# First two gate weight blocks cast to bf16 in DRAM during the projections, and the bias additions moved ahead of them

## The chip, the cores and the metric

The program runs on the 8 cores of one Trainium2 chip, each core on its own batch element, with the weights the same for all. The time is the device time of the slowest core, in microseconds. Cores 0 to 3 form one die, 4 to 7 the other.

## What is computed

One "macaron" layer on x (2048 tokens of 2048 channels for each core):

```
x = x + 0.5 * ffn(layernorm(x))          # ffn: rounded activations times sign-like weights
left  = gelu(ln(x) @ Wl + bl)            # 2048 -> 2560
conv  = causal_conv4(ln(x) @ Wr + br)    # depthwise, 4 taps
r, i  = sigmoid(conv @ Wa + ba), sigmoid(conv @ Wi + bi)     # the gates, 2560 -> 2560 each
a     = exp(-8 * softplus(-lam) * r)
h_t   = a_t * h_(t-1) + sqrt(1 - a_t^2) * (i_t * conv_t)     # scan over the tokens
x = x + (left * h) @ Wo + bo
x = x + 0.5 * ffn(layernorm(x))
```

## The kernel before

Everything is written by hand: each engine has a program of its own, and semaphores tie them. TensorE goes through five stages: the first ffn (L835), the projections (L949, L997), the gates (L1010, then L1077), the output product with Wo (L1092), and the second ffn (L884). The large products are done by Winograd's scheme with seven products P1 to P7 in place of eight, so the weight blocks have to be added to each other on VectorE before they are used.

The projections run in 19 periods n = 0 to 18, each one pair of 128-column output blocks. Periods 8 to 17 make the right branch, and there VectorE and ScalarE also convolve. In each period GpSimd issues, once P2 of the period is done, the loads of the weights that are used two periods later: `wv` (L657), `w21` and `w22` (L660, L663, named w in the views), all of them read as f32 and written as bf16, so casts in the DMA. Behind them it issues `add_bo` (L667), a DMA that adds the output bias (`vbo`, broadcast over 128 rows) onto 128 rows of x in DRAM (`s_x1`). `store_sums` and `load_w4` (L702, L696) handle weights of the second ffn in periods 0 to 6. All of these stand in one software queue, q0, and start in the order in which they are issued.

The convolved blocks u do not fit in the on-chip memory. SyncE stores 13 of them (L555, `s_u`) in the other queue, q1, and brings them back (L550) in three groups at the end of the projections: five after P6 of period 18, four after P7 and four after P4. They are waited for by count on `u_in[0]`, `u_in[1]`, `u_in[2]`.

The gates begin with a direct product for block 0 (L1010): `wgt[0]` against the 20 blocks of u in the order U_ORDER. Before block number 7 in that order it waits for `u_in[0]`, before number 12 for `u_in[1]`, before number 16 for `u_in[2]`. VectorE meanwhile makes the differences `tu` (L1834) of the u that have come, and then the sums `gs` of the weights in `wgt[1]`. `load_wy` and `load_wx` (L682, L685) fill `wgt`, block b from `WG[b]` (f32 in DRAM, 128 x 5120) as bf16. Block 0 is loaded in period 17 of GpSimd's loop, after P5 of period 18, block 1 when `u_in[2]` has been reached.

The line of a DMA in the profile is the line of its statement or one beside it: L657 is `wv`, L660 and L663 are `w21` and `w22`, L667 is `add_bo`, L682 and L685 are `wgt`, L754 is the cast of Wo to bf16 in DRAM (`s_wo`), done block by block in the gate stage.

Of the kernel before, what the change touches and what calls it, by code (L numbers as in the profile page):

```python
# [8 lines left out]
BF16 = mybir.dt.bfloat16  # L9
# [130 lines left out]
def pair_done(k, p):  # L140

    return 4 + PAIRS.index((k, p)) + 1
# [91 lines left out]
def declare(nc, M):  # L234
    dt = nc.dram_tensor
    M.xN = dt("xN", [T, D], F32, kind="ExternalInput").ap()
    M.WfT = dt("WfT", [D, D], F32, kind="ExternalInput").ap()
    M.WP = dt("WP", [20, 128, 4096], F32, kind="ExternalInput").ap()
    M.WG = dt("WG", [20, 128, 5120], F32, kind="ExternalInput").ap()
    M.WO = dt("WO", [4, 128, 10240], F32, kind="ExternalInput").ap()  # L240
    M.vec = dt("vec", [128, NVEC], F32, kind="ExternalInput").ap()
    M.vbo = dt("vbo", [1, D], F32, kind="ExternalInput").ap()
    M.OUT = dt("out", [T, D], F32, kind="ExternalOutput").ap()
    M.s_x1 = dt("s_x1", [T, D], F32, kind="ExternalOutput").ap()
    M.s_x2 = dt("s_x2", [T, D], F32, kind="ExternalOutput").ap()
    M.s_left = dt("s_left", [H, T], BF16, kind="ExternalOutput").ap()
    M.s_u = dt("s_u", [SPILLED * 128, T], BF16, kind="ExternalOutput").ap()
    M.s_g = dt("s_g", [H, T], BF16, kind="ExternalOutput").ap()
    M.s_wo = dt("s_wo", [4, 128, 10240], BF16, kind="ExternalOutput").ap()
    M.s_w8 = dt("s_w8", [8, 128, 8192], F8, kind="ExternalOutput").ap()  # L250


def allocate(nc, E_, M, S):
# [82 lines left out]
    def sem(name):  # L336
        return E_(nc.semaphore(name))

    def sems(name, n):
        return [sem("%s%d" % (name, i)) for i in range(n)]  # L340
# [79 lines left out]
    S.g_out = sem("g_out")  # L420
    S.wo_in = sems("wo_in", 3)
    S.wo_cast = sem("wo_cast")
    S.xs_in = sems("xs_in", NXS)
    S.xs_st = sems("xs_st", NXS)
    S.wo_mm = sem("wo_mm")
# [36 lines left out]
def rows(j):  # L462
    return slice(j * 128, (j + 1) * 128)
# [22 lines left out]
def x_count(f, j):  # L486

    s = j % NX[f]
    earlier = len(range(s, NTL, NX[0])) if f == 1 and s < NX[0] else 0
    return 16 * (j // NX[f] + 1 + earlier)  # L490
# [159 lines left out]
def gpsimd_program(po, M, S):  # L650
# [5 lines left out]
    def load_wv(s):  # L656
        po.dma_start(out=M.wv[s % 2][:], in_=M.WP[weight_tile(s)][:, 0:2048]).then_inc(S.wv_in[s % 2], 16)  # L657

    def load_w21(s):
        po.dma_start(out=M.w21[s % 2][:], in_=M.WP[weight_tile(s)][:, 2048:3072]).then_inc(S.wv_in[s % 2], 16)  # L660

    def load_w22(s):
        po.dma_start(out=M.w22[s % 3][:], in_=M.WP[weight_tile(s)][:, 3072:4096]).then_inc(S.w22_in[s % 3], 16)  # L663

    def add_bo(j):
        po.wait_ge(S.x_st[j % NX[0]], x_count(0, j))
        po.dma_start(out=M.s_x1[rows(j), :], in_=M.vbo.to_broadcast([128, D]),  # L667
                     accum_op=ALU.add).then_inc(S.bo_acc, 16)
# [10 lines left out]
    load_wv(0)  # L679

    def load_wy(b):
        po.dma_start(out=M.wgt[b % 2][:, 1280:5120], in_=M.WG[b][:, 1280:5120]).then_inc(S.wg_in[b % 2], 16)  # L682

    def load_wx(b):
        po.dma_start(out=M.wgt[b % 2][:, 0:1280], in_=M.WG[b][:, 0:1280]).then_inc(S.wgx_in[b % 2], 16)  # L685

    def load_w4(c):
        if c == 0:
            po.wait_ge(S.wq_st, 16 * 32)
            po.wait_ge(S.zn_done, NTL)  # L690
            po.wait_ge(S.x_st[0], x_count(0, 15))
            po.wait_ge(S.x_st[1], x_count(0, 11))
        if c >= 2:
            po.wait_ge(S.tw, 4 * (c - 1))
        for i, piece in enumerate((P1, B12, P2, P3)):
            po.dma_start(out=M.w4[c % 2][i][:],  # L696
                         in_=M.s_w8[piece][:, c * 1024:(c + 1) * 1024]).then_inc(S.w4_in[c % 2], 16)

    def store_sums(c):
        po.wait_ge(S.tw, 4 * c + 4)  # L700
        for i, piece in enumerate((P5, P6, P7, P4)):
            po.dma_start(out=M.s_w8[piece][:, c * 1024:(c + 1) * 1024],  # L702
                         in_=M.wt[c % 2][i][:]).then_inc(S.wt_st[c % 2], 16)
# [19 lines left out]
    for n in range(NP):  # L723
        if n + 3 <= NP:
            po.wait_ge(S.pr_mm, pair_done(n, P2))
            po.wait_ge(S.ws, 4 * (n + 1))
            load_wv(n + 3)
            load_w21(n + 3)
            load_w22(n + 3)
        if n >= 3:  # L730
            add_bo(n - 3)
        for c in W_SUMS[n]:
            store_sums(c)
            if c + 2 < 8:
                load_w4(c + 2)
        if n == NP - 2:
            po.wait_ge(S.pr_mm, pair_done(NP - 1, P5))
            load_wy(0)
            load_wx(0)
    po.wait_ge(S.cv_done, KH)  # L740
    po.wait_ge(S.u_in[2], 64)
    load_wy(1)
    load_wx(1)
    for b in range(2, KH):
        po.wait_ge(S.gt_mm, gate_done(b - 2, P2) if b > 2 else 4)
        if b > 2:
            po.wait_ge(S.g_sum, 4 * (b - 2))
        load_wy(b)
        if b > 2:
            po.wait_ge(S.gt_mm, gate_done(b - 2, P4))  # L750
        load_wx(b)
        if b < 18:
            k, o = (b - 2) // 4, (b - 2) % 4 * 2560
            po.dma_start(out=M.s_wo[k][:, o:o + 2560], in_=M.WO[k][:, o:o + 2560]).then_inc(S.wo_cast, 16)  # L754
# [41 lines left out]
    for i in range(4):  # L796
        po.wait_ge(S.wo_ev, i)
        o = (i % 2) * 2560
        po.dma_start(out=M.wo1[i // 2][:, o:o + 2560],
                     in_=M.s_wo[1][:, i * 2560:(i + 1) * 2560]).then_inc(S.wo_in[0], 16)  # L800
    for k, first, apart in ((2, 8, 3), (3, 20, 2)):
        for i in range(4):
            po.wait_ge(S.wo_ev, first + apart * i)
            o = slice(i * 2560, (i + 1) * 2560)
# [1138 lines left out]
def build_nc():  # L1943
    nc = bass.Bass("TRN2", target_bir_lowering=False)
    M, S = Mem(), Sig()
    declare(nc, M)
    with ExitStack() as ctx:
        allocate(nc, ctx.enter_context, M, S)
        blk = ctx.enter_context(nc.Block())

        @blk.sync
        def _(sp):
            sync_program(sp, M, S)

        @blk.gpsimd
        def _(po):
            gpsimd_program(po, M, S)

        @blk.tensor
        def _(pe):  # L1960
            tensor_program(pe, M, S)

        @blk.scalar
        def _(a):
            scalar_program(a, M, S)

        @blk.vector
        def _(v):
            vector_program(v, M, S)

    return nc
# [48 lines left out]
```

## Time and profile before

| | |
|---|---|
| time before, median of 3 runs | 1909.77 us (1907.87 to 1911.85) |
| the profiled execution | 1919.67 us, span of its slowest core (5) 1918.1 us |
| spans of its eight cores | 1899.6 to 1918.1 us |
| TensorE busy on core 5 | 1818.2 us of the span (95%) |
| VectorE, ScalarE, GpSimd busy | 61%, 41%, 10% |
| DMA issued by GpSimd (q0), by SyncE (q1) | 193.48 MB, 101.05 MB |

Busy time of TensorE is the largest, so the idle time in front of its instructions is what a faster kernel would have to take away. All eight cores are in the trace, and what a core waits for differs from core to core. The bytes of the DMA views are those written; a cast from f32 reads twice as much.

### The profile page before, as it was taken

Reading aid. Unit: us, or ns where it says so; the run is one execution under the profiler, and the core shown is the slowest. Engines: PE = TensorE matmul, PEld = TensorE weight load, DVE = VectorE, ACT = ScalarE, POOL = GpSimd, SP = SyncE. Lnnn points to the kernel's source line nnn. Section 1 sums busy time; section 2 is a strip of 40 time slices with the busy share of each in tenths; the row PEclk is TensorE's granted clock in tenths of the full one; section 3 lists DMA queues with packets and bytes.
Section 4 is the critical chain, followed back from the end, with each engine's and each line's share of the span. In section 5 each row is a group of like instructions: output and inputs, shape, how many; then the busy total and the mean of one; then the engine's idle time right before and its main releaser. Section 6 shows DMA issues by size and latency. Waiting matters only on the chain.

```text
span 1918.1 us, 23908 instructions; the slowest of 8 cores (1899.6 to 1918.1 us)
## 1 busy us (share of the span) xinstructions
PE 1818.2 (95%) x8582; PEld 831.4 (43%) x8582; DVE 1166.6 (61%) x1352; ACT 795.5 (41%) x734; POOL 185.1 (10%) x320
## 2 busy tenths in 40 slices
PE   0596999999999999999999999999999999999998
PEld 0243444444444444444444444444444444444443
DVE  6664663444436777767665656656666656675554
ACT  4676775322223333335556565665661000001110
POOL 2000110132211111000000000000001000000000
PEclk9998999999999999999999999999999999999999
DMA  9656654556985665575453645535349678757763
GB/s 292 222 146 174 186 167 110 127 143 147 169 153 103 129 131 119 101 217 114 113 120 87 137 81 109 105 86 118 66 143 331 181 195 231 192 147 264 214 182 121
DMA packets 146245, 296.07 MB, mean 154 GB/s; under 512 B 70416, under 2 KB 74640, under 8 KB 133840
## 3 DMA queue, kind: packets, MB, share of 16 engines
q0 software_dynamic: 40160, 193.48, 42.0%
q1 hardware_dynamic: 105968, 101.05, 18.8%
q8 instruction: 70, 1.15, 0.2%
q14 instruction: 47, 0.39, 0.1%
HBM read 250.97 MB, written 113.25 MB: 190 GB/s over the span
## 4 chain that ended last, share of the span: by engine, by line
PE 88%; DMA 7%; DVE 3%; issue 1%; ACT 1%; POOL 1%; another core or an unknown queue 0%; DVEq 0%; POOLq 0%; ACTq 0%; SPq 0%
PE pp L1077 30%; PE pp L997 22%; PE pp L1092 13%; PE pp L884 10%; PE pp L835 9%; DMA wf<-WfT 3%; PE pp L1010 2%; DMA gatB<-s_g 2%; PE pp L949 1%; DMA xqT<-xq 1%; DVE uacc L1728 1%; DMA s_x<-x 1%; PE pp L904 1%; DMA x<-xN 0%; ACT wq L1238 0%
## 5 line engine op out<-in xcount | busy, mean ns | idle before, releaser
L835 PE MATMUL pp<-wq,xqT 128*128 128x512 fp8e4 x1024 | 229.3, 385 | 11.9 <-DMA xqT<-xq 8.5
L997 PE MATMUL pp<-tz,ws 128*128 128x512 f16 x912 | 203.2, 379 | 0.5 <-DVE pp L1705 0.5
L1077 PE MATMUL pp<-u,wgt 128*128 128x512 bf16 x760 | 170.2, 379 | 0.0
L1077 PE MATMUL pp<-tu,gs 128*128 128x512 bf16 x760 | 170.2, 379 | 0.0
L1077 PE MATMUL pp<-u,gs 128*128 128x512 bf16 x760 | 170.1, 379 | 0.0
L835 PEld LDWEIGHTS pp<-wq,xqT 128*128 128x128 f16 x1024 | 100.7, 99 | 134.1 <-issue 20.6
L1092 PE MATMUL pp<-wo,gatB 128*128 128x512 bf16 x640 | 140.3, 382 | 2.8 <-DMA gatB<-s_g 2.8
L1092 PE MATMUL pp<-wo,gatA 128*128 128x512 bf16 x640 | 138.6, 379 | 0.0
L997 PE MATMUL pp<-z,wv 128*128 128x512 f16 x608 | 137.4, 379 | 0.0
L997 PEld LDWEIGHTS pp<-tz,ws 128*128 128x128 bf16 x912 | 89.2, 98 | 108.4 <-issue 1.0
L1575 DVE SCALAR_TENSOR_TENSOR z<-pp,tok,z 128x1024 f32<-128x1024 f32 (+1 forms) x57 | 72.0, 1264 | 76.8 <-PE pp L884 76.8
L1728 DVE SCALAR_TENSOR_TENSOR uacc<-rin,vecs,uacc 128x2045 f32<-128x2045 f32 (+1 forms) x40 | 93.9, 2348 | 37.8 <-ACT uacc L1318 35.7
L1077 PEld LDWEIGHTS pp<-u,gs 128*128 128x128 bf16 x760 | 74.4, 98 | 89.7
L1077 PEld LDWEIGHTS pp<-u,wgt 128*128 128x128 bf16 x760 | 74.4, 98 | 89.7
L1077 PEld LDWEIGHTS pp<-tu,gs 128*128 128x128 bf16 x760 | 74.0, 98 | 90.3 <-issue 1.5
L884 PE MATMUL pp<-wr,S 128*128 128x512 fp8e4 x512 | 113.1, 379 | 0.0
L1092 PEld LDWEIGHTS pp<-wo,gatB 128*128 128x128 bf16 x640 | 63.0, 98 | 79.8 <-issue 5.5
L1802 DVE TENSOR_TENSOR_SCAN gi<-ga,misc,gi 128x1024 f32<-128x1024 f32 x40 | 93.9, 2348 | 4.0 <-DVE gi L1796 4.0
L1092 PEld LDWEIGHTS pp<-wo,gatA 128*128 128x128 bf16 x640 | 62.6, 98 | 75.5
L1902 DVE TENSOR_TENSOR xs<-pp,xs 128x512 f32<-128x512 f32 x64 | 44.2, 691 | 79.5 <-PE pp L1092 71.4
L997 PEld LDWEIGHTS pp<-z,wv 128*128 128x128 bf16 x608 | 59.5, 98 | 71.7
L1162 ACT ACTIVATE yy<-z,tok,tok 128x2048 f32<-128x2048 f32 x16 | 33.5, 2095 | 134.6 <-DVE xqq L1477 124.9
(175 smaller groups left out, 2500.1 us busy)
## 6 DMA issues: line engine op xcount, KB each, us to landing
wgt<-WG POOLq DMA_DIRECT2D x20, 960.0 KB, 10.4
x<-xN POOLq DMA_DIRECT2D x16, 1024.0 KB, 7.5
wf<-WfT POOLq DMA_DIRECT2D x16, 1024.0 KB, 37.0
s_x<-x POOLq DMA_DIRECT2D x16, 1024.0 KB, 5.7
s_x<-vbo POOLq DMA_DIRECT2D x16, 1024.0 KB, 15.4
xs<-s_x SPq DMA_DIRECT2D x64, 256.0 KB, 5.8
s_x<-xs SPq DMA_DIRECT2D x64, 256.0 KB, 4.0
z<-s_x POOLq DMA_DIRECT2D x16, 1024.0 KB, 6.9
```

The source lines that it names most:

```text
L835: return pe.matmul(p[:, q * 512:(q + 1) * 512], M.xqT[0][j % len(M.xqT[0])][:, c * 128:(c + 1) * 128], M.wqh[h][c][:, q * 512:(q + 1) * 51 ...
L884: mm = pe.matmul(slot[:, q * 512:(q + 1) * 512], left[:, o + c * 128:o + (c + 1) * 128], M.wr[2 * p + c // 4][:, w:w + 512], start=(fresh ...
L904: t = pe.transpose(M.ptr[3][:, c * 128:(c + 1) * 128], M.zn[:, c * 128:(c + 1) * 128], M.ident[:])
L997: mm = pe.matmul(slot[:, q * 512:(q + 1) * 512], left[:, o + c * 128:o + (c + 1) * 128], right[:, m:m + 512], start=(fresh and c == 0), st ...
L1010: mm = pe.matmul(M.pq[m][:, q * 512:(q + 1) * 512], M.wgt[0][:, k:k + 128], M.u[c][:, o:o + 512], start=first, stop=last)
L1077: mm = pe.matmul(slot[:, k:k + 512], left[:, o + c * 128:o + (c + 1) * 128], right, start=(fresh and c == 0), stop=(c == 9), skip_group_ch ...
L1092: mm = pe.matmul(M.pq[wo_slot(n)][:, (n % 2) * 512:(n % 2 + 1) * 512], M.gat[tb // 8][c][:, (tb % 8) * 128:(tb % 8 + 1) * 128], w, start=( ...
L1162: a.activation(out=M.y[1][:], in_=M.x[1][j % NX[1]][:], func=AF.Identity, scale=tok(M, NS2, j), bias=tok(M, NB2, j)).then_inc(S.v_done, 1)
L1575: v.scalar_tensor_tensor(out, slot[:, cols], tok(M, SC2, 2 * n + j), out, ALU.mult, ALU.add).then_inc(S.w_ev, 1)
L1728: then(v.scalar_tensor_tensor(uacc[:, d:], rin[:, 0:T - d], vcol(VCW, 20 * (3 - d) + b), uacc[:, d:], ALU.mult, ALU.add))
L1802: v.tensor_tensor_scan(M.gi[kh][:], M.ga[:], M.gi[kh][:], misc(M, HL if kh else ZERO), ALU.mult, ALU.add).then_inc(S.g_scan, 1)
L1902: v.tensor_tensor(M.xs[n % NXS][:], M.pq[wo_slot(n)][:, (n % 2) * 512:(n % 2 + 1) * 512], M.xs[n % NXS][:], ALU.add).then_inc(S.wo_ev, 1)
```

## The change

Three edits, all in GpSimd's program. The addition of the bias is no longer one tile a period in periods 3 to 18, but one a period in 3 to 8 and two a period in 9 to 13, so that all 16 have been issued by period 13. In periods 9 to 12 a cast of half a gate block goes from `WG` to a new bf16 tensor `s_wg` in DRAM behind them. The loads of gate blocks 0 and 1 read `s_wg`, with nothing to cast, and GpSimd waits for the four casts before the first of them.

```
+    M.s_wg = dt("s_wg", [2, 128, 5120], BF16, kind="ExternalOutput").ap()
...
     def load_wy(b):
-        po.dma_start(out=M.wgt[b % 2][:, 1280:5120], in_=M.WG[b][:, 1280:5120]).then_inc(S.wg_in[b % 2], 16)
+        src = M.s_wg if b < 2 else M.WG
+        po.dma_start(out=M.wgt[b % 2][:, 1280:5120], in_=src[b][:, 1280:5120]).then_inc(S.wg_in[b % 2], 16)
...
-        if n >= 3:
-            add_bo(n - 3)
+        for j in ((n - 3,) if 3 <= n < 9 else (2 * n - 12, 2 * n - 11) if 9 <= n < 14 else ()):
+            add_bo(j)
...
+        if 9 <= n < 13:
+            b, o = (n - 9) // 2, (n - 9) % 2 * 2560
+            po.dma_start(out=M.s_wg[b][:, o:o + 2560], in_=M.WG[b][:, o:o + 2560]).then_inc(S.wg_cast, 16)
         if n == NP - 2:
+            po.wait_ge(S.wg_cast, 64)
             po.wait_ge(S.pr_mm, pair_done(NP - 1, P5))
             load_wy(0)
             load_wx(0)
```

`load_wx` is changed as `load_wy` is. First the order on GpSimd in periods 9 and 10, before (the loads of a period, then one addition):

```order
L657 DMA wv_128<-WP 128x2048
L660 DMA w_0_130<-WP 128x1024
L663 DMA w_0_132<-WP 128x1024
L667 DMA s_x<-vbo 128x2048
L657 DMA wv_129<-WP 128x2048
L660 DMA w_1_131<-WP 128x1024
L663 DMA w_1_133<-WP 128x1024
L667 DMA s_x<-vbo 128x2048
```

The same two periods on GpSimd in the changed kernel, whose line numbers are two higher up to the additions (L742 is the cast into `s_wg`):

```order
L659 DMA wv_128<-WP 128x2048
L662 DMA w_0_130<-WP 128x1024
L665 DMA w_0_132<-WP 128x1024
L669 DMA s_x<-vbo 128x2048 x2
L742 DMA s_wg<-WG 128x2560
L659 DMA wv_129<-WP 128x2048
L662 DMA w_1_131<-WP 128x1024
L665 DMA w_1_133<-WP 128x1024
L669 DMA s_x<-vbo 128x2048 x2
L742 DMA s_wg<-WG 128x2560
```

Each of these periods now holds one more addition and a cast, all ahead of the next period's loads. Next the end of the projections on GpSimd before, from the loads of period 16 on:

```order
L657 DMA wv_129<-WP 128x2048
L660 DMA w_1_131<-WP 128x1024
L663 DMA w_1_133<-WP 128x1024
L667 DMA s_x<-vbo 128x2048 x2
L682 DMA wgt_172<-WG 128x3840
L685 DMA wgt_172<-WG 128x1280
L667 DMA s_x<-vbo 128x2048
L682 DMA wgt_173<-WG 128x3840
```

And the same place in the changed kernel:

```order
L659 DMA wv_129<-WP 128x2048
L662 DMA w_1_131<-WP 128x1024
L665 DMA w_1_133<-WP 128x1024
L685 DMA wgt_172<-s_wg 128x3840
L689 DMA wgt_172<-s_wg 128x1280
L685 DMA wgt_173<-s_wg 128x3840
```

The three additions are gone from here, the one between the two gate blocks among them, and the blocks come from `s_wg`.

## Rows read from the trace of the kernel before

**Rows 1.** Span and granted TensorE clock of four cores.
```profile
core 1: 1912.3 us, clock 0.995
core 2: 1907.7 us, clock 0.997
...
core 5: 1918.1 us, clock 0.993
...
core 7: 1909.9 us, clock 0.995
```

**Rows 2.** Waits of TensorE, core 5: total us, times, longest us.
```profile
PE pp L835 <- DMA xqT<-xq: 8.5, 1, 8.5
PE pp L997 <- DVE p L1721: 3.7, 1, 3.7
```

**Rows 3.** TensorE's wait for u, on cores 0, 1, 2 and 7.
```profile
PE pp L1010 <- DMA u<-s_u: 2.3, 1, 2.3
PE pp L1010 <- DMA u<-s_u: 4.1, 2, 2.7
PE pp L1010 <- DMA u<-s_u: 1.8, 1, 1.8
PE pp L1010 <- DMA u<-s_u: 1.7, 1, 1.7
```

**Rows 4.** Timeline of core 1, end of projections: start us, us, engine, line.
```profile
786.52 0.57 POOL L682 DMA_DIRECT2D wgt<-WG  x1 [34.61 <-PE pp L997]
...
796.40 3.11 SPq L550 DMA_DIRECT2D u<-s_u  x5
...
815.79 10.52 PE L1010 MATMUL pp<-u,wgt 128*128 128x512 bf16 x48
816.03 1.78 SPq L550 DMA_DIRECT2D u<-s_u  x4
...
827.73 3.61 PE L1010 MATMUL pp<-u,wgt 128*128 128x512 bf16 x16 [1.41 <-DMA u<-s_u]
834.03 22.57 PE L1010 MATMUL pp<-u,wgt 128*128 128x512 bf16 x96 [2.70 <-DMA u<-s_u]
```

**Rows 5.** The same product on core 5, in its timeline.
```profile
828.71 34.70 PE L1010 MATMUL pp<-u,wgt 128*128 128x512 bf16 x160
```

**Rows 6.** Windows of core 1: us, busy of the engines, PEclk, DMA share, GB/s.
```profile
651.90:676.10 24.20, 24.20 (x114) 10.98 (x112) 19.16 (x15) 9.38 (x8) 2.54 (x5) 1.00 0.69 131
641.00:645.00 4.00, 4.00 (x20) 1.83 (x19) 3.15 (x4) 1.56 (x2) 0.00 (x0) 1.00 1.05 249
...
788.00:831.00 43.00, 37.38 (x167) 16.17 (x165) 22.63 (x21) 12.57 (x10) 0.53 (x1) 0.96 0.98 234
825.00:830.00 5.00, 3.59 (x18) 1.50 (x16) 2.32 (x4) 0.00 (x0) 0.00 (x0) 1.00 1.02 405
```

**Rows 7.** Windows of core 5, a period and its cast loads.
```profile
616.20:640.40 24.20, 24.20 (x114) 10.95 (x113) 19.38 (x15) 9.52 (x8) 2.50 (x4) 1.00 0.62 130
618.00:624.00 6.00, 6.00 (x30) 2.73 (x28) 5.72 (x7) 1.11 (x1) 1.62 (x3) 1.00 0.97 143
```

**Rows 8.** Issue to landing of w, then s_x (vbo), core 1, 590 to 760.
```profile
DMA to landing us min/median/max: 11.2/12.4/15.0
DMA to landing us min/median/max: 18.0/19.6/24.7
```

**Rows 9.** DMA issues: KB each, median us to landing.
```profile
s_wo<-WO POOLq DMA_DIRECT2D x16, 640.0 KB, 7.6
```

**Rows 10.** Timeline of core 1: loads of period 12, and their first use.
```profile
676.05 0.55 POOL L657 DMA_DIRECT2D wv<-WP  x1 [21.66 <-PE pp L997]
...
677.62 0.94 POOL L667 DMA_DIRECT2D s_x<-vbo  x1
...
702.91 3.40 PE L997 MATMUL pp<-z,wv 128*128 128x512 f16 x15
...
705.56 0.68 DVE L1692 TENSOR_TENSOR ws<-w,w 128x1024 bf16<-128x1024 bf16 x1
```

More of the change, by code:

```diff
@@ L422, in allocate @@
     S.wo_cast = sem("wo_cast")
+    S.wg_cast = sem("wg_cast")
     S.xs_in = sems("xs_in", NXS)
@@ L681, in load_wy @@
     def load_wy(b):
-        po.dma_start(out=M.wgt[b % 2][:, 1280:5120], in_=M.WG[b][:, 1280:5120]).then_inc(S.wg_in[b % 2], 16)
+        src = M.s_wg if b < 2 else M.WG
+        po.dma_start(out=M.wgt[b % 2][:, 1280:5120], in_=src[b][:, 1280:5120]).then_inc(S.wg_in[b % 2], 16)
     def load_wx(b):
-        po.dma_start(out=M.wgt[b % 2][:, 0:1280], in_=M.WG[b][:, 0:1280]).then_inc(S.wgx_in[b % 2], 16)
+        src = M.s_wg if b < 2 else M.WG
+        po.dma_start(out=M.wgt[b % 2][:, 0:1280], in_=src[b][:, 0:1280]).then_inc(S.wgx_in[b % 2], 16)
     def load_w4(c):
```

## The prediction

> **What bounds the kernel now.** I read the spans of the cores first, then TensorE's waits on each core, then the timeline and the DMA share around the only wait that the change can reach. TensorE has no stop longer than a few us past the first ffn, so only such stops are to be had. The four cores shown differ by 10 us, and the time is that of the last. In the profiled execution this is core 5 with 1918.1 us, which together with what lies around the span makes 1919.67 us, 9.9 us above the median of the timed runs [rows 1]. What made core 5 last is a wait of 8.5 us for a transposed tile in the first ffn, long before the change. It also waits 3.7 us at the end of the projections, for VectorE [rows 2]. Neither is touched, and core 5 never waits for u.
>
> Four other cores do: 2.3 us on core 0, 4.1 on core 1, 1.8 on core 2 and 1.7 on core 7 [rows 3]. These are the waits of the first gate product (L1010) for the blocks that come back from DRAM. The reader should look at core 1. Its product starts at 815.79 and, with two stops of 1.41 and 2.70 us, ends at 834.03 + 22.57 = 856.6, so it takes 40.8 us. Core 5 needs 34.7 us without a stop. The stop thus costs 6.1 us, 4.1 of them the wait and the other 2.0 slower matmuls, in a stretch where the granted clock is 0.96 on average [rows 4 to 6].
>
> Why are the u late there? The DMA engines of core 1 are busy 0.98 of the 43 us from 788 to 831 [rows 6]. The work in it is wgt block 0, issued at 786.5, an addition of the bias right behind it, then 13 blocks of u in three groups, the first issued at 796.4 and the last at 816.0 [rows 4]. It is a backlog, and the change takes two pieces out of it.
>
> **What the change removes.** First, the addition. No row shows one alone. From below, 1.05 MB at the 249 GB/s of a stretch in which additions and stores run is 4.2 us. From above, on core 1 the addition lands 19.6 us after its issue, which is 1.6 us after that of wv, so at 21.2. The w land 12.4 us after their own issue, some 0.8 us after wv, so at 13.2. The difference is 8.0 us, with stores of u beside it [rows 6, 8, 10]. I take 5 us, near the lower end, since the upper one holds other work. Second, wgt block 0 becomes a plain copy of 1.31 MB. At the 143 GB/s of casts this is 9.2 us [rows 7]. Plain loads of u reach 405 GB/s when they are alone and 249 is the nearest row for a mixed stretch, so the copy is 3.2 to 5.3 us [rows 6]. That saves 3.9 to 6.0 us, say 5. Together 10 us of a backlog of 42 go, with bounds of 8 and 14.
>
> What is needed when? The 160 matmuls of the product take 34.7 us without a stop, and its first half does four for each block of u, 0.87 us. So number 12 is due at 815.8 + 10.4 = 826.2 and number 16 at 829.7 [rows 4, 5]. They came at 827.7 and 834.0 [rows 4]. Ten us less of backlog bring the last group to 824, or to the time that its own 2.1 MB need after the issue at 816.0 to 817.8: 5.2 us at 405 GB/s and 2 us to start, 825. Either is ahead of 829.7. Even with 8 us it is 826. The waits for u go on all four cores, and what comes after is not nearer: core 5 shows the whole passage without a stop [rows 5]. The gain is 6.1 us on core 1, by the same ratio of 1.5 us to a us of wait up to 3.4, 2.7 and 2.5 on cores 0, 2 and 7, and nothing on core 5.
>
> Block 1 of the gates lands sooner too. That gives nothing, since only VectorE waits for it and TensorE does not wait behind VectorE.
>
> **What it adds.** In periods 9 to 12 a second addition and a cast of half a block stand in q0 ahead of the next period's loads, and in period 13 a second addition. GpSimd's own issue time is 0.94 us for an addition and 0.55 for a load, so some 1.5 us more in a period where it waits 21.7 [rows 10]: nothing. The wait for the four casts comes five periods after the last of them: nothing, and only the wgt load is queued behind it. The DMA engines are the question. A period of 24.2 us uses 0.62 of them on core 5, 15.0 us, and 0.69 on core 1, 16.7 us [rows 6, 7]. The addition adds 4.2 to 8.0 (5 taken). The cast of 0.66 MB adds 4.6 at 143 GB/s, and at most the 7.6 us from issue to landing of the casts of Wo, which are of the same size [rows 7, 9]. I take 4.6, since landing times hold a start and neighbours. That is 24.6 us on core 5 and 26.3 on core 1, against 24.2: a queue that grows by 0.4 and 2.1 us a period, 2 and 8 us after four. From both ends it is 23.8 to 30.6 on core 5 and 25.5 to 32.3 on core 1, so 0 to 26 and 5 to 32 us.
>
> What cover is there? Of the loads of period 12, issued at 676.05, TensorE needs wv at 702.91. VectorE needs w21 and w22 at 705.56; they were issued ahead of the addition at 677.62 and landed by 677.1 + 12.4 = 689.5 [rows 8, 10]. So 16 us can be lost there, and 8 are. The stores of u share the engines from the other queue and have a whole period until their buffer is used again. I therefore cost the addition at nothing, hidden in the idle third of the DMA engines. If the cover is gone, each us of backlog beyond 16 to 19 stops TensorE for about one.
>
> **The rule that speaks against.** By the Trainium skill (DMA: Bandwidth & Descriptors, Specifications) HBM gives one core of a pair about 358 GB/s. Reads and writes of such a period come to some 9.3 MB, 26 us by that figure, an estimate; the trace goes above the figure where a core loads u (405 GB/s), so it is no firm ceiling for one core. The rival below is worked without it.
>
> **The sum.** In the profiled execution: 0 us for core 5, so about 1918 of 1918.1, if the same core is again so late in the first ffn. In the timed runs the last core is at about 1908, 1.6 us being around the span: no core can have been as late as core 5 was. Cores 1, 2 and 7 of the profile lie at 1912.3, 1907.7 and 1909.9, and would come to 1906.2, 1905.0 and 1907.4. The last of those falls from 1912.3 to 1907.4, or, if core 7 is the last, from 1909.9 to 1907.4. Cores as fast as 4 to 6 are not the last but for the start. I take 2.3 us as the mean between 0 and 4.9: 1909.8 - 2.3 = **1907.5 us**.
>
> **Rivals.**
> 1. *The waits go and the last core gains 0 to 6 us* (the forecast, 0.60). For it: the DMA share of 0.98 ahead of the waits. Range of its own 1904 to 1910.
> 2. *The queue in the projections overflows* (0.27), the other side. Every core of a pair now casts and adds for most of a period, and core 1's loads, that land in 12.4 us, may be so slow because another core uses the memory. At 30 us a period the backlog after four is 23 us, 7 beyond the cover, and at the upper bound of 32.3 it is 32, 16 beyond. It decides from 28.2 us a period (4 us over, four times, is 16). VectorE would then wait at L1692 and TensorE at P5 or P1 of periods 13 to 15. Less the gain of 2 this gives 1912 to 1924. Against it: the middle values sum to 26.3.
> 3. *Nothing is gained at the slowest core* (0.13): the u stay late because the 6.8 MB of them fill the queue by themselves, or the last core is one like core 5. Time 1909 to 1910.
>
> **How the numbers follow.** A measurement of this kernel tells about 0.2%, 3.8 us, from no change. Of the first case a third gives more than that (a last core like core 1), 0.20 in all, and 0.40 do not. Of the second 0.18 is over 3.8 us slower and 0.09 within. The third is within. So faster 0.20, same 0.62, slower 0.18. The range leaves out the gains over 6 us and the overflow near its upper bound: 1904 to 1915.
>
> **What would show it.** No wait of L1010 for u on any core, and the product in 34.5 to 35 us on all eight. Additions and casts in periods 9 to 12 landing later each period, the DMA share at 0.95 or more from period 9 to 13 and below 0.5 from 14 on. Loads of w in period 13 landing 20 to 25 us after their issue, with no wait of L997 for w or wv. The prediction is wrong if L997 waits for a load or for VectorE's L1692, or if the waits for u stay.

## The result: 2% slower, with TensorE waiting for projection weights

The changed kernel takes 1951.15 us (median) against 1910.81 us for the kernel before on the same chip. The ratio is 1.0204, with a 95% interval of 1.0179 to 1.0230, so 34 to 44 us are lost. One execution of the changed kernel, at 2101.3 us, was disturbed on one die and is in the median but not in the ratio. The profiled execution took 1947.45 us.

The spans of all its cores, to be held against [rows 1]:

```profile
core 0: 1945.9 us, clock 0.987
core 1: 1938.7 us, clock 0.989
core 2: 1932.3 us, clock 0.990
core 3: 1945.5 us, clock 0.987
core 4: 1931.1 us, clock 0.989
core 5: 1943.3 us, clock 0.987
core 6: 1934.9 us, clock 0.989
core 7: 1945.8 us, clock 0.986
```

Every core is slower, by 24.6 to 45.9 us of its own span, so the cause is in all of them. The waits of TensorE on core 0, of the changed kernel, show it (total us, times, longest us). Lines of the later functions are 8 higher: L1005 was L997, L1018 was L1010.

```profile
PE pp L1005 <- DMA w<-WP: 33.2, 3, 12.5
...
PE pp L1005 <- DVE p L1729: 3.7, 1, 3.7
```

The first line is new. There was no such wait before on any core; now it is 27.0 to 34.3 us on all eight. The 3.7 us for VectorE are unchanged. The timeline of TensorE on core 0 shows where (start us, us, engine, line, what; in brackets the wait):

```profile
668.32 5.58 PE L1005 MATMUL pp<-z,wv 128*128 128x512 f16 x16 [12.53 <-DMA w<-WP]
704.63 6.20 PE L1005 MATMUL pp<-z,wv 128*128 128x512 f16 x16 [10.01 <-DMA w<-WP]
742.20 6.18 PE L1005 MATMUL pp<-z,wv 128*128 128x512 f16 x16 [10.65 <-DMA w<-WP]
```

These are the P1 of the periods 13, 14 and 15, the place where `wv` is first used. The semaphore that P1 waits for counts `w21` too, and the view names w as the last to come. The 16 matmuls behind each wait take 5.6 to 6.2 us where they took 3.62, so 7.1 us more in all. The stops cost 33.2 + 7.1 = 40.3 us on this core. That is as much as the medians differ by; the span of core 0 itself grew by 44.4 us, that of core 1 by 26.4, as each execution has other small waits besides.

The windows of core 0 around them (busy of each engine, PEclk, DMA share, GB/s). They follow GpSimd's periods 10 to 13, as it issued the loads of period 9 at 580.5, of 10 at 604.7 and of 13 at 691.8; the last of the four has no cast:

```profile
605.00:629.00 24.00, 24.00 (x113) 10.87 (x112) 19.17 (x15) 9.29 (x7) 3.84 (x7) 1.00 1.00 158
629.00:653.00 24.00, 24.00 (x113) 10.83 (x111) 18.96 (x15) 9.36 (x7) 3.74 (x7) 1.00 1.02 128
653.00:692.00 39.00, 26.47 (x114) 11.44 (x113) 19.40 (x15) 9.36 (x7) 4.08 (x7) 0.82 1.02 139
692.00:729.00 37.00, 26.99 (x114) 11.46 (x112) 19.31 (x15) 9.36 (x7) 3.45 (x6) 0.86 1.01 137
```

The DMA share is 1.00 or more in each of these periods (0.96 from 581 to 605), where it was 0.69 and 0.62 [rows 6, 7]. Yet the rate is 128 to 158 GB/s, scarcely above the 130 of before. The queue is full without moving more. The granted clock falls to 0.82 and 0.86 in the periods with a stop. From issue to landing, first for w, then for the additions, on core 0 between 590 and 800 us:

```profile
DMA to landing us min/median/max: 6.4/37.8/53.2
...
DMA to landing us min/median/max: 36.0/60.1/72.5
```

Before, these were 12.4 and 19.6 at the median on core 1 [rows 8], and 7.1 and 14.8 on core 0. What the change was to do it did. The first gate product runs without a stop on every core, also on core 3, whose 0.6 us before the change rows 3 leave out. Here it is on core 1:

```profile
852.90 34.70 PE L1018 MATMUL pp<-u,wgt 128*128 128x512 bf16 x160
```

It took 40.8 us there before, with two stops [rows 4].

### The profile page after: what moved, and what is told of

It reads as the page before. It is cut to its first block, busy times and chain, and to the rows that moved or that the text cites. A ratio compares the mean times of both kernels' runs of the same rounds, so it can differ in the third digit from the quotient of the medians.

```text
span 1945.9 us, 23913 instructions; the slowest of 8 cores (1931.1 to 1945.9 us)
## 1 busy us (share of the span) xinstructions
PE 1822.9 (94%) x8582; PEld 831.3 (43%) x8582; DVE 1166.4 (60%) x1352; ACT 795.4 (41%) x734; POOL 187.5 (10%) x324
## 4 chain that ended last, share of the span: by engine, by line
PE 83%; DMA 10%; DVE 3%; ACT 2%; issue 1%; POOL 1%; another core or an unknown queue 0%; DVEq 0%; ACTq 0%; POOLq 0%
PE pp L1085 30%; PE pp L1005 19%; PE pp L1100 12%; PE pp L892 9%; PE pp L843 9%; DMA w<-WP 5%; DMA wf<-WfT 2%; PE pp L1018 2%; DMA gatB<-s_g 2%; PE pp L957 1%; DVE uacc L1736 1%; PE pp L912 1%; DMA wr<-s_w 1%; DMA x<-xN 0%; DMA s_x<-x 0%
## 5 line engine op out<-in xcount | busy, mean ns | idle before, releaser
L1005 PE MATMUL pp<-tz,ws 128*128 128x512 f16 x912 | 203.2, 379 | 0.5 <-DVE pp L1713 0.5
L1005 PE MATMUL pp<-z,wv 128*128 128x512 f16 x608 | 144.6, 393 | 33.2 <-DMA w<-WP 33.2
L1005 PEld LDWEIGHTS pp<-tz,ws 128*128 128x128 bf16 x912 | 89.1, 98 | 108.5 <-issue 1.0
L1005 PEld LDWEIGHTS pp<-z,wv 128*128 128x128 bf16 x608 | 61.0, 101 | 111.1 <-issue 44.1
## 6 DMA issues: line engine op xcount, KB each, us to landing
wgt<-WG POOLq DMA_DIRECT2D x18, 960.0 KB, 12.1
```

The lines of the kernel that those rows point to most:

```text
L1005: mm = pe.matmul(slot[:, q * 512:(q + 1) * 512], left[:, o + c * 128:o + (c + 1) * 128], right[:, m:m + 512], start=(fresh and c == 0), st ...
```

## The experiments

Three theories stood after the result. A: additions of cores that share a memory slow each other, and the second addition of a period is what overflows. B: the cast from DRAM to DRAM does. C: all traffic together does, in proportion to its bytes.

### The two halves of the change by themselves

The casts alone: the additions stay one a period.

```
-        for j in ((n - 3,) if 3 <= n < 9 else (2 * n - 12, 2 * n - 11) if 9 <= n < 14 else ()):
-            add_bo(j)
+        if n >= 3:
+            add_bo(n - 3)
```

> The casts of the gate blocks into DRAM stand as in the change, the bias additions stay one a period up to period 18. Theory A (the two cores of a pair slow each other's additions to half speed, so the second addition of a period costs about 14 us of the DMA engines where 5 were taken): a period then holds 15 to 17 us of work plus a cast of about 5.5, under 24.2 us, so L997/L1005 waits for no load and the time is within 0.2% of before, 1906 to 1912. Theory B (the cast from DRAM to DRAM is what fills the queue): TensorE waits for w most of the 33 us, 1935 to 1950. Theory C (all traffic together passes what the memory of a pair gives, in proportion to bytes): the cast is 2.0 of the 4.1 MB added in reads and writes, so about half of the loss, 1920 to 1935.

Measured: ratio to before 0.9998 (0.9987 to 1.0009), no wait for w on any core. Core 1 from 605 to 700 us:

```profile
605.00:700.00 95.00, 95.00 (x441) 43.06 (x440) 75.15 (x56) 36.54 (x28) 11.63 (x19) 1.00 0.98 150
```

The DMA engines are all but full, and TensorE is still busy for all 95 us. Theory B falls. So does the 1920 to 1935 that was expected of C, which left out that a queue with idle time hides work; that traffic counts by its bytes is not refuted by it. The same window of core 1 before has a share of 0.73 and 133 GB/s. So one cast a period costs 0.25 of 24.2 us, 6.0 us, with what it slows beside it (8.2 us on core 0, 0.63 to 0.97).

The additions alone, with the loads of the gate blocks from f32 as before:

```
-        if n >= 3:
-            add_bo(n - 3)
+        for j in ((n - 3,) if 3 <= n < 9 else (2 * n - 12, 2 * n - 11) if 9 <= n < 14 else ()):
+            add_bo(j)
```

> The additions stand as in the change (two a period in 9 to 13), without the casts; the gate blocks are loaded from f32. Theory A: a period holds about 11.5 us of loads and stores plus two additions of 10 us, 31.5 us, 7 to 8 over the 24.2; five such periods less the cover of 16 us make TensorE wait 15 to 25 us for w, so 1922 to 1938. Theory B: no wait for w, 1906 to 1912. Theory C: about half of the loss, 1920 to 1935, which this run alone does not tell from A.

Measured: 1.0058 (1.0040 to 1.0076), 1924.89 us at the median, waits for w of 6.1 to 11.1 us on all cores. The ratio makes 8 to 15 us. The time is near the low end of what A gave, and the wait is below the 15 to 25 us expected. Casts alone cost nothing that can be measured, additions alone 11 us, both together 39 us: a queue that hides work until it is full and then hides none.

### What the additions read

The changed kernel with a bias row of its own for each partition, 12 KB apart:

```
-    M.vbo = dt("vbo", [1, D], F32, kind="ExternalInput").ap()
+    M.vbo = dt("vbo", [128, D + 1024], F32, kind="ExternalInput").ap()
...
-        po.dma_start(out=M.s_x1[rows(j), :], in_=M.vbo.to_broadcast([128, D]),
+        po.dma_start(out=M.s_x1[rows(j), :], in_=M.vbo[:, 0:D],
```

> The changed kernel, but each partition's addition reads a bias row of its own in DRAM (128 rows, 12 KB apart) and not one row of 8 KB that all 128 read. If the additions are slow because all DMA engines read the same few KB (theory A1), they land much sooner, the wait for w falls from 33 us to below 10, time 1910 to 1925. If it is the reading and writing of the sum's rows, or the traffic as such (A2, C), nothing changes: 1944 to 1955, additions landing at about 60 us.

Measured: 1.0186 (1.0168 to 1.0204), and 28.3 to 35.6 us of wait for w on cores 0 to 3. The loss is that of the changed kernel within the intervals. That all engines read the same 8 KB is not what is slow.

A plain copy in the place of each addition (the bias is left out of the result):

```
-        po.dma_start(out=M.s_x1[rows(j), :], in_=M.vbo.to_broadcast([128, D]),
-                     accum_op=ALU.add).then_inc(S.bo_acc, 16)
+        po.dma_start(out=M.s_b[rows(j), :], in_=M.vbo.to_broadcast([128, D])).then_inc(S.bo_acc, 16)
```

> The changed kernel, but what add_bo issues is a plain copy of the broadcast bias row into a scratch tensor in DRAM, same bytes written, same places; the bias is left out of the sum. Theory A2 (it is the reading of the sum's rows, so the addition as such, that slows where two cores of a pair do it at once): the copies write 1 MB in 3 to 4 us, a period holds 10.5 us of loads and stores, 5.5 of cast and 8 of copies, 24 us, so the wait for w falls from 33 us to 0 to 3 and the time to 1908 to 1914. Theory C (bytes written to DRAM as such): the wait is halved at most, 1925 or more.

Measured: 1.0050 (1.0027 to 1.0074), waits for w of 3.8 to 11.0 us. Core 1 from 605 to 700 us:

```profile
605.00:700.00 95.00, 94.36 (x439) 42.61 (x437) 75.82 (x55) 36.09 (x27) 12.20 (x23) 1.00 0.99 171
```

The same bytes are written at 171 GB/s, where the changed kernel has 145 on this core. Three quarters of the lost time are gone. But lost time is only what lies above the cover, so this is not the additions' share of the queue. By the shapes and these rates a period of 4.85 MB takes 33.4 us with two additions and 28.4 with two copies: 5 us less for the two. The stops agree. In periods 13 to 15 they lie 33.4 to 38.3 us apart in the changed kernel, over all cores, and 27.6 to 31.7 with the copies. So plain copies fill the queue too, and TensorE waits up to 11.0 us where 0 to 3 was expected. Reading the sum's rows and adding, which A2 held to be the cause, is a part of the cost and not the most of it. C, by bytes written, falls too: the time is under its 1925, and the wait less than half.

Half an addition, over columns 0 to 1023 (the bias is left out of the other half):

```
-        po.dma_start(out=M.s_x1[rows(j), :], in_=M.vbo.to_broadcast([128, D]),
+        po.dma_start(out=M.s_x1[rows(j), 0:1024], in_=M.vbo[:, 0:1024].to_broadcast([128, 1024]),
```

> The changed kernel with each addition over columns 0 to 1023 only; the bias is left out for the other half. Ten us of engine time for a whole addition when both cores add makes 10 for the two halves of a period; with 10.5 of loads and stores and 5.5 of cast a period holds 26, 2 over the 24.2, five times 10, under the cover of 16. So no or almost no wait for w, 1908 to 1914. If each addition costs mainly by itself and not by its bytes, the wait stays above 20 us, 1932 or more.

Measured: 1.0041 (1.0026 to 1.0056), waits for w of 0.6 to 12.4 us. Neither of the two expectations was met. By the shapes a period now writes 1.05 MB of weights, 1.05 of halved additions, 0.66 of cast and 1.05 of u, so 3.8 MB. The window of core 1 from 605 to 700 has 129 GB/s, which makes 29.5 us a period, 3.5 more than I had and 3.9 less than with whole additions. Half the bytes save less than half the time of an addition.

A rival is left here. An addition also reads the rows that it adds to, and a copy does not. Counted with what is read from DRAM and written to it, the bias left out, a period has 9.3 MB in the changed kernel, and 7.2 to 7.3 with the additions alone, with the copies and with the halves. At the rates of core 1 (145 GB/s written, 148, 171 and 129) these are 278, 259, 254 and 244 GB/s. So a limit on all the bytes that two cores read and write would explain nearly as much as a slowness of additions. It does not explain all: the run with the casts alone has 7.2 MB a period as well and kept up. Which traffic pays, and how much, stays open.

### Fewer cores

The changed kernel on one core alone, then on two, then on two given as 0 and 2. The outputs of the cores left out are copies, so only a part of the work is done.

```
-    res = run_bass_kernel_spmd(nc, in_maps, core_ids=list(range(n)))
+    res = run_bass_kernel_spmd(nc, in_maps, core_ids=list(range(1)))
```

> The changed kernel on core 0 alone, the other seven idle (their outputs are copies of its own; seven eighths of the work are left out). Theory A (two cores that share a memory and add at the same time halve each other's rate): additions run at over 190 GB/s, a period holds 6.5 + 2.7 + 10.2 + 4 = 23 to 24 us, no wait of L1005 for w or under 3 us, additions of the doubled periods landing in 20 to 28 us; span 1895 to 1905. If two additions in one queue, or an addition beside a cast of the same core, are what makes it slow: the same 25 to 33 us of waits, span 1930 or more.

> The changed kernel on cores 0 and 1. Theory A: with both cores of a pair at work the full loss is there, waits for w of 25 to 33 us on both, spans 1930 to 1946. If the eight cores of the chip share what is short: the waits lie much nearer to those of one core, under 10 us.

> The changed kernel on two cores that stand two apart, 0 and 2. If the pairs are neighbours (0 and 1, 2 and 3), these two share no memory, and theory A gives what one core alone gives: no wait for w above 3 us. If any two cores slow each other, the waits are those of cores 0 and 1.

Measured: 1888.15 us on one core, with no wait for w. On two, 1949.02 us, with 26.2 and 32.6 us. On the two given as 0 and 2, 1946.70 us, with 30.1 and 36.5 us. The window of one core alone, and then that of core 0 of two:

```profile
605.00:700.00 95.00, 95.00 (x442) 43.08 (x441) 75.41 (x57) 37.20 (x28) 12.83 (x20) 1.00 0.86 187
```

```profile
605.00:700.00 95.00, 81.82 (x372) 36.41 (x370) 66.63 (x50) 29.11 (x22) 12.63 (x20) 0.95 1.01 142
```

This is the run that decides. The instructions are the same. Alone, a core moves 187 GB/s at a share of 0.86, and its additions land 15.3 us after their issue at the median. Its doubled periods begin earlier, at 567, so the window of the four with a cast tells more:

```profile
569.00:665.00 96.00, 96.00 (x447) 43.40 (x445) 75.81 (x57) 37.09 (x28) 14.97 (x23) 1.00 0.93 202
```

Two additions and a cast take 0.93 of a period of 24.2 us, 22.5 us, and the queue keeps up. With one neighbour the core moves 142 GB/s at 1.01, its additions land after 49.7 us, and the loss is all there. Six more cores add nothing: eight have 139 and 145. So what is short is shared by two cores. Which two, the third run does not tell: the trace lists its cores as 0 and 1, so the pair may have been neighbours after all, and what was expected of cores that share nothing did not come.

The kernel before on one core:

```
-    res = run_bass_kernel_spmd(nc, in_maps, core_ids=list(range(n)))
+    res = run_bass_kernel_spmd(nc, in_maps, core_ids=list(range(1)))
```

> The kernel before on core 0 alone (the outputs of the other seven are copies of its own; seven eighths of the work are left out), beside the changed kernel on one core, which took 1888.2 us. There a period of the changed kernel was hidden, so the difference is what the change is worth where no other core uses the memory. Theory A: the additions and casts are hidden in both, and the u do not stop L1010 in either or for less than 2 us, so 1886 to 1892, the same within 0.2%. If the u are late for their own sake: a wait of L1010 of 2 us or more and 1890 to 1894, which the change would have removed.

Measured: 1886.68 us (2 runs, 1885.59 to 1887.77) against 1888.15 of the changed kernel (1886.09 to 1890.21), and no wait of L1010 for u. Where nobody shares, no cost and no gain of the change can be measured in two executions of each, and the wait that it removes is not there either.

### Other places for the same work

One addition a period from period 0, none after 15, no casts:

```
-        if n >= 3:
-            add_bo(n - 3)
+        if n < NTL:
+            add_bo(n)
```

> The kernel before, with one addition a period from period 0 on (j = n), so that the last is issued in period 15 and none stands near the end of the projections; no casts. My prediction's first step was that the backlog ahead of the u is what stops L1010. If so the waits for u shrink to under 1 us on all cores and the slowest core gains 0 to 4 us, 1906 to 1910. Rival: the u fill the queue by themselves, waits as before, 1908 to 1912. Risk: in periods 0 to 6 the additions stand beside the weights of the second ffn, and if they are slowed there L997 waits for w.

Measured: 0.9994 (0.9984 to 1.0005), 1911.43 us at the median, no wait of L1010 for u on any core, and a wait of L997 for w of 1.0 us on core 3 and 0.5 on core 7.

The same with the casts in periods 9 to 12, and in periods 13 to 16 (against the changed kernel):

```
-        for j in ((n - 3,) if 3 <= n < 9 else (2 * n - 12, 2 * n - 11) if 9 <= n < 14 else ()):
-            add_bo(j)
+        if n < NTL:
+            add_bo(n)
...
-        if 9 <= n < 13:
-            b, o = (n - 9) // 2, (n - 9) % 2 * 2560
+        if 13 <= n < 17:
+            b, o = (n - 13) // 2, (n - 13) % 2 * 2560
```

The first run has only the upper edit, the second has both.

> The casts as in the change (periods 9 to 12), but one addition a period from period 0 to 15, none doubled. A period of 9 to 12 then is that of the run with the casts alone, full to about 23.9 of 24.2 us and not over: no wait for w above 1 us. No addition stands at the end of the projections and the gate blocks are bf16: no wait of L1010 for u. Sum as the additions from 0 alone, 1907 to 1912; the casts add nothing to it. Rival: two reliefs at the end of the projections give more than one, 1904 to 1907.

> As the run with one addition a period from 0 and the casts, but the casts stand in periods 13 to 16, where the stores of u have ended or end, and the last addition is in period 15. Theory A: no period is over 24.2 us and the queue is empty again before the end, no wait for w, none of L1010; 1906 to 1911, the same as the additions alone within 2 us. If the casts meet the loads of the last weights, a wait of L997 of 1 to 5 us and up to 1915.

Measured: 0.9995 (0.9984 to 1.0006) and 0.9994 (0.9984 to 1.0005), medians 1911.52 and 1910.88 us, no wait for w and none for u. All three repair the changed kernel, and none can be told from the kernel before. The casts add nothing to the moved additions.

The waits for u are thus gone in four of these kernels, and the slowest core is not measurably faster. Part of it may be given back later. In the run with the casts alone TensorE waits for `gatB` at the output product on seven of eight cores, longest on core 6, where the kernel before had such a wait on cores 1 and 5 only:

```profile
PE pp L1100 <- DMA gatB<-s_g: 5.6, 1, 5.6
```

With the additions from period 0 it is three cores, up to 3.4 us. That this is where the gain goes was not tested, and a gain of 2 us, 0.12%, lies inside every interval here.

## Why the prediction was wrong

*The place and the kind were right.* The backlog before the u was real: no core waits for u any more, and the product takes 34.7 us. What happened instead of a gain was named as rival 2, with a chance of 0.27: the queue overflows in periods 9 to 13, and TensorE is stopped in periods 13 to 15, from 28.2 us a period on. Its price, 1912 to 1924 us, was too low by 27 us and more.

*The step that failed* is the size of the second addition: "The addition adds 4.2 to 8.0 (5 taken)". It adds 11.4 on core 0. With one addition and a cast the share there is 0.97 of 24.2 us, 23.5 us. With two, the 4.85 MB that a period writes by the shapes (1.05 weights, 2.10 additions, 0.66 cast, 1.05 u) at the 139 GB/s of that core need 34.9 us. The stops say the same or more: the loads that end them land 36.3 and 37.6 us apart, a period's work each. The upper bound was too low too. It came from periods with one addition, in which the neighbour's additions can fall at another time. That they meet most of the time once the queues of both cores are full is argued, not shown.

*The cast* was put at 4.6 us, at most 7.6, and is 6.0 to 8.2, again with the slowing of what runs beside it. So a period sums to 34.9 us on core 0 and 33.4 on core 1. For core 1 26.3 were taken and 32.3 was the end of the range; core 0, with a share of 0.63 before, goes with core 5, for which they were 24.6 and 30.6.

*The cover* was put a little too high. P1 needs `w21` as well as `wv`. On core 1 `w21` had landed by 689.5, and P1 began at 702.91 [rows 8, 10]: 13 us of cover and not 16 to 19. (These loads are those of period 13, not 12, which changes nothing.) The first stop, on core 0, comes after two doubled periods: the load issued at 628.8 lands 39.5 us later, 12.5 us after P1 could have begun. From then on each period costs its excess over 24.2 us: 36.3 and 37.6 are 12.1 and 13.4 too much, and the next stops are 10.0 and 10.7 us, with 2.0 and 2.6 us of slower matmuls before them. The second addition of period 13 stops nobody on this core: P1 of period 16 runs without a wait (on cores 4 and 6 it waits 0.7 and 3.0 us). What had no term was the clock behind three stops, 7.1 us.

*The trace of before had the row.* The two additions that are issued one behind the other at the end of the projections are a trial of what the change does. Core 0 and then core 4, from 757 to 767 us:

```profile
757.00:767.00 10.00, 10.00 (x48) 4.51 (x46) 5.48 (x5) 6.06 (x5) 0.00 (x0) 1.00 0.99 110
```

```profile
757.00:767.00 10.00, 10.00 (x48) 4.55 (x47) 7.78 (x7) 2.73 (x3) 0.00 (x0) 1.00 0.92 191
```

At much the same share core 0 moves 110 GB/s and core 4 moves 191. By the clocks of their own spans cores 0 and 1 issue these two additions 3.5 us apart, and cores 4 and 5 12.8 us apart. The trace does not line the cores up in time, so that core 0's neighbour added at that moment and core 4's did not is argued, from this and from the runs on one and two cores. At 110 GB/s an addition of 1.05 MB is 9.5 us. The prediction took the rate of a mixed stretch of core 1, 249 GB/s, as the price from below and never asked it of another core. It named the neighbour in rival 2, as a reason for the 12.4 us after which w lands on core 1, and then kept middle values that assume none.

*The rule that spoke against*, about 358 GB/s for one core of a pair (Trainium skill, DMA: Bandwidth & Descriptors, Specifications), was set aside because one core once exceeded it. By it a period was 26 us, an estimate from 9.3 MB, and the measured 34.9 is more still. The 9.3 MB leave out the 2.10 MB of bias that the additions read; whether those count is not shown, and with them the estimate is 32 us. One core alone stays within its period, as such a shared limit has it. The traffic of both cores counts, and a peak of one core says nothing about it.

*The gain.* 2.3 us were taken for the last core. The four kernels without waits for u measure 0.9994 to 0.9998 of before, each with 1 inside its interval, so the size of the gain stays open and is under 0.16%.

## What to carry to other kernels

A queue with idle time hides added work until it is full and the cover is used up, and after that every microsecond is paid. So work out the sum of a period, and take each term from a stretch in which all cores are as busy as they will be after the change. Before DMA work is doubled in a place, look for a row where two of the same transfers stand together on two cores, and prefer the price of the slowest core. Spreading the same transfers one a period, from an earlier period on, removed the same wait here at no cost that could be measured.

## What the runs showed of the hardware

The same mix of additions, casts, loads and stores moves 202 GB/s on one core in its doubled periods, with the DMA engines busy 0.93 of the time. With a second core at work each moves 142 at 1.01 or more, and eight cores are no worse than two. Plain copies of the same bytes at the same places held 171 GB/s on core 1 with all eight at work, where additions had 145. A bias row of its own for each partition made no difference, and additions of half the bytes saved less than half.
